# Scaling the attention probabilities on ScalarE, and normalising k on GpSimd

### What is the reference?

```python
q = _rmsnorm(q, q_norm_w)          # q * rsqrt(mean(q*q) + 1e-5) * w, over the head's 128 columns
k = _rmsnorm(k, k_norm_w)
scores = jnp.einsum('bhqd,bhkd->bhqk', q, k) * scale + attention_mask
probs = jax.nn.softmax(scores.astype(jnp.float32), axis=-1)
out = jnp.einsum('bhqk,bhkd->bhqd', probs, v)
x = x + jnp.tanh(g_xattn[0]) * (out.reshape(b, q_len, H * HD) @ Wo.T)
```

### Which lines change?

The scaling of the probabilities in the first attention layer is done on ScalarE, as a copy with a factor per row; VectorE keeps the reciprocal, which it now computes ahead of the next tile's row minimum. The product of k with its inverse root is done on GpSimd, right behind the root. The mean square of q and k is computed on ScalarE, behind the sums of squares, and q's columns of sums, means and roots are doubled, one set for each of the two tiles of a half head. The second attention layer keeps its scaling on VectorE.

```diff
             def inverse_root(H, what, x):
                 n = H * 3 + ROOTS[what, x]
-                src, dst = (q_mean, q_inv) if what == "q" else (k_mean, k_inv)
+                c = slice(4 * x, 4 * x + 4)
+                src, dst = (q_mean[:, c], q_inv[:, c]) if what == "q" else (k_mean, k_inv)
                 pool_inv_root(pool, A[0]["meansq"], made(n), A[0]["inv"], src, dst)
+                if what == "kv":
+                    pool.wait_ge(A[0]["inv"], made(n))
+                    pool.tensor_tensor(kn, kn, k_inv.unsqueeze(2).broadcast_to([P, CT, HD0]), ALU.mult).then_inc(A[0]["kn"], 1)
...
+            def normalise(n, s):                                  # ScalarE
+                act.wait_ge(A[0]["rowinv"], made(n))
+                act.activation(probs0[:, s % 2, :], probs0[:, s % 2, :], ACT.Copy, scale=rowinv[:, s % 4:s % 4 + 1])\
+                   .then_inc(A[0]["probs"], 1)
...
                 if layer == 0 and what in ("q", "kv"):            # project_hi, ScalarE
-                    wait(act, S["meansq"], H * 3 + (x if what == "q" else 2))
-                    sums, first = (q_sum, 0) if what == "q" else (k_sum, 2 * x)
+                    root = H * 3 + (x if what == "q" else 2)
+                    wait(act, S["meansq"], root - 2)
+                    sums, first = (q_sum, 4 * x) if what == "q" else (k_sum, 2 * x)
...
                     last.then_inc(S["pj_act"], 1)
+                    if (what, x) in ROOTS:
+                        act.wait_ge(S["pj_act"], made(n))
+                        wait(act, S["inv"], root - 2)
+                        sums, means = (q_sum[:, 4 * x:4 * x + 4], q_mean[:, 4 * x:4 * x + 4]) if what == "q" else (k_sum, k_mean)
+                        act.activation(means, sums, ACT.Copy, bias=EPS, scale=1.0 / HD0).then_inc(S["meansq"], 1)
...
             def attention(layer, i, prev=True, more=True, current=True):       # ScalarE
                 for s in range(TILES if current else HALF):
                     n = i * TILES + s
+                    if layer == 0 and ((current and s >= 1) or (prev and s < 1)):
+                        normalise(n - 1, s - 1)
                     if current:
                         exponentials(layer, n, s)
...
             def normalise(layer, n, s):                           # VectorE
                 dve.wait_ge(S["exp"], made(n, 2))
                 dve.reciprocal(rowinv[:, col], rowsum[:, col]).then_inc(S["rowinv"], 1)
+                if layer == 0:
+                    return
                 dve.wait_ge(S["rowinv"], made(n))
                 dve.tensor_scalar(probs[:, s % 2, :], probs[:, s % 2, :], rowinv[:, col], None, ALU.mult)\
                    .then_inc(S["probs"], 1)
...
-            def mean_square(sums, dst):                           # VectorE
-                dve.tensor_scalar(dst, sums, 1.0 / HD0, EPS, ALU.mult, ALU.add).then_inc(A[0]["meansq"], 1)
...
-            def normalise_k(H):                                   # VectorE
-                S = A[0]
-                dve.wait_ge(S["inv"], made(H * 3 + 2))
-                dve.tensor_tensor(kn, kn, k_inv.unsqueeze(2).broadcast_to([P, CT, HD0]), ALU.mult).then_inc(S["kn"], 1)
...
             def early(i, s):                                      # VectorE
...
-                if r == 5:
-                    normalise_k(H)
...
             def attention(layer, i, prev=True, more=True, current=True):       # VectorE
                 for s in range(TILES if current else HALF):
                     n = i * TILES + s
+                    if layer == 0 and ((current and s >= 1) or (prev and s < 1)):
+                        normalise(layer, n - 1, s - 1)
                     if current:
                         row_shift(layer, n, s)
                         if layer == 0 and (more or s < HALF):
                             early(i, s)
-                    if (current and s >= 1) or (prev and s < 1):
+                    if layer == 1 and ((current and s >= 1) or (prev and s < 1)):
                         normalise(layer, n - 1, s - 1)
```

More of the change, by code:

```diff
@@ L179, in build @@
         waiter = cols(8)
-        k_sum, q_sum = cols(4), cols(4)
-        k_inv, q_inv = cols(4), cols(4)
-        k_mean, q_mean = cols(4), cols(4)
+        k_sum, q_sum = cols(4), cols(8)
+        k_inv, q_inv = cols(4), cols(8)
+        k_mean, q_mean = cols(4), cols(8)
         shift, rowsum, rowinv = cols(4), cols(4), cols(4)
@@ L1056, in project_hi @@
                 if layer == 0 and what in ("q", "kv"):
-                    wait(act, S["meansq"], H * 3 + (x if what == "q" else 2))
-                    sums, first = (q_sum, 0) if what == "q" else (k_sum, 2 * x)
+                    root = H * 3 + (x if what == "q" else 2)
+                    wait(act, S["meansq"], root - 2)
+                    sums, first = (q_sum, 4 * x) if what == "q" else (k_sum, 2 * x)
                     for r in range(GRP if what == "q" else 2):
                         c = r * HD0 if what == "q" else 2 * r * HD0
-                        to = (first + r) * HD0
+                        to = (first + r) % 4 * HD0
                         last = act.activation(squares[:, to:to + HD0], psum[:, bank, c:c + HD0], ACT.Square,
@@ L1289, in normalise @@
                 S = A[layer]
-                probs = probs0 if layer == 0 else probs1
+                probs = probs1
                 col = slice(s % 4, s % 4 + 1)
@@ L1323, in add_to_x @@
                                          in1=x_sb[:, t % TT, :], op0=ALU.mult, op1=ALU.add).then_inc(S["x_done"], 1)
-            def mean_square(sums, dst):
-                dve.tensor_scalar(dst, sums, 1.0 / HD0, EPS, ALU.mult, ALU.add).then_inc(A[0]["meansq"], 1)
             def project_lo(layer, n, bank, what, x, b, H):
                 S = A[layer]
+                if layer == 0 and what == "q":
+                    return
                 dve.wait_ge(S["pj_act"], made(n))
@@ L1343, in project_lo @@
                     return
-                if what == "q":
-                    mean_square(q_sum, q_mean)
-                    return
                 (lo, src), (hi, _) = projected0(what, x, b, 1, bank), projected0(what, x, b, 0, bank)
@@ L1352, in project_lo @@
                 lo_part(dve, (hi, lo), src).then_inc(S["pj_done"], 1)
-                if what == "kv" and x == 1:
-                    mean_square(k_sum, k_mean)
             def normalise_q(H, x, n, bank):
@@ L1364, in normalise_q @@
                 dve.tensor_tensor(qn.rearrange("p (h n) -> p h n", h=GRP), psum[:, bank, :].rearrange("p (h n) -> p h n", h=GRP),
-                                  q_inv.unsqueeze(2).broadcast_to([P, GRP, HD0]), ALU.mult).then_inc(S["pj_done"], 1)
-            def normalise_k(H):
-                S = A[0]
-                dve.wait_ge(S["inv"], made(H * 3 + 2))
-                dve.tensor_tensor(kn, kn, k_inv.unsqueeze(2).broadcast_to([P, CT, HD0]), ALU.mult).then_inc(S["kn"], 1)
+                                  q_inv[:, 4 * x:4 * x + 4].unsqueeze(2).broadcast_to([P, GRP, HD0]), ALU.mult).then_inc(S["pj_done"], 1)
             def early(i, s):
@@ L1423, in attention_layer @@
                     q0, q1, qT0, qT1, kv0, kv1, kT = all_projections(0)
-                    project_lo(0, *q0, 0)
                     normalise_q(0, 0, q0[0], q0[1])
-                    project_lo(0, *q1, 0)
                     normalise_q(0, 1, q1[0], q1[1])
@@ L1429, in attention_layer @@
                         project_lo(0, *pj, 0)
-                    normalise_k(0)
                     project_lo(0, *kT, 0)
```

### What does the profiler show before the change?

The page is one execution under the profiler, slowest core; times in us unless marked ns, Lnnn a source line. Parts: engine busy times, 40 slices in busy tenths (PEclk is TensorE's granted clock), DMA queues, the critical chain, the costliest instruction groups (busy, mean ns, idle before and its releaser), DMA issues.

```text
span 1339.4 us, 18828 instructions
## 1 busy us (share of the span) xinstructions
PE 1162.4 (87%) x6196; PEld 963.0 (72%) x6196; DVE 891.5 (67%) x1788; ACT 567.0 (42%) x1493; POOL 362.1 (27%) x250
## 2 busy tenths in 40 slices
PE   3778989899898989998778868899999999768998
PEld 2667777787777777786656656778888878556786
DVE  4477777877777778766467783466575666666663
ACT  3354645555454555644232121354454544443100
POOL 3164554726364563611000030011120110003000
PEclk9898989999998989988878988899999999888999
DMA  5021121202021121101131010012010010021000
GB/s 180 1 79 48 50 78 39 70 31 78 31 78 47 47 78 33 53 33 55 49 101 44 0 30 7 10 32 70 24 37 6 23 29 1 22 101 63 1 0 32
DMA packets 27815, 60.08 MB, mean 45 GB/s; under 512 B 3922, under 2 KB 6995, under 8 KB 27764
## 3 DMA queue, kind: packets, MB, share of 16 engines
q1 hardware_dynamic: 27060, 58.88, 13.7%
q10 hardware_dynamic: 704, 0.53, 0.1%
HBM read 51.01 MB, written 8.39 MB: 44 GB/s over the span
## 4 chain that ended last, share of the span: by engine, by line
PE 44%; issue 26%; POOL 15%; DVE 9%; ACT 4%; DMA 1%; POOLq 0%; SPq 0%; ACTq 0%; DVEq 0%
PE psum L216 13%; PE psum L217 12%; PE psum L218 12%; DVE pairs L221 4%; POOL pairs L321 4%; PE psum L703 3%; POOL small L345 3%; POOL plain L451 2%; POOL plain L453 2%; POOL plain L445 2%; ACT pairs L1039 1%; POOL plain L455 1%; POOL pairs L666 1%; PE psum L890 1%; PE psum L844 1%
## 5 line engine op out<-in xcount | busy, mean ns | idle before, releaser
L216 PE MATMUL psum<-pairs 128*128 128x512 f32 (+7 forms) x1584 | 606.1, 383 | 15.6 <-DVE pairs L221 7.1
L217 PE MATMUL psum<-pairs 128*128 128x512 f32 (+7 forms) x1584 | 577.3, 364 | 0.0
L218 PE MATMUL psum<-pairs 128*128 128x512 f32 (+7 forms) x1584 | 576.3, 364 | 0.0
L221 DVE TENSOR_TENSOR pairs<-psum,pairs 128x512 fp32r<-128x512 f32 (+4 forms) x480 | 280.4, 613 | 275.1 <-ACT pairs L1039 191.1
L216 PEld LDWEIGHTS psum<-pairs 128*128 128x128 f32 (+2 forms) x1584 | 303.3, 191 | 69.3 <-issue 14.9
L218 PEld LDWEIGHTS psum<-pairs 128*128 128x128 f32 (+2 forms) x1584 | 301.7, 190 | 49.1
L217 PEld LDWEIGHTS psum<-pairs 128*128 128x128 f32 (+2 forms) x1584 | 304.0, 192 | 39.0
L321 POOL TENSOR_TENSOR pairs<-plain,pairs 128x512 fp32r<-128x512 f32 (+2 forms) x120 | 161.6, 1351 | 427.6 <-ACT pairs L315 427.6
L703 PE MATMUL psum<-ident,plain 128*128 128x128 f32 x896 | 139.8, 285 | 74.2 <-DVE plain L1296 53.7
L345 POOL TENSOR_TENSOR small<-small 128x4 f32<-128x4 f32 (+1 forms) x61 | 61.2, 1004 | 473.6 <-DVE small L1503 252.0
L1027 ACT ACTIVATE plain<-plain,small 128x512 f32<-128x512 f32 x128 | 92.7, 724 | 221.5 <-DVE small L1284 221.5
(11 more groups left out here) (101 smaller groups left out, 871.6 us busy)
## 6 DMA issues: line engine op xcount, KB each, us to landing
plain<-w SPq DMA_DIRECT2D x80, 256.0 KB, 2.6
w_scratch<-plain SPq DMA_DIRECT2D x14, 512.0 KB, 2.6
plain<-w_scratch SPq DMA_DIRECT2D x14, 512.0 KB, 3.2
plain<-w_w SPq DMA_DIRECT2D x14, 512.0 KB, 4.2
plain<-w_qkv SPq DMA_DIRECT2D x24, 192.0 KB, 2.3
plain<-ffn_w SPq DMA_DIRECT2D x14, 256.0 KB, 2.8
plain<-w_o SPq DMA_DIRECT2D x16, 192.0 KB, 2.6
plain<-ctxT SPq DMA_DIRECT2D x4, 512.0 KB, 6.5
```

Source lines behind the costliest of these rows:

```text
L216: pe.matmul(o, a[0], b[0], start=first, stop=False)
L217: pe.matmul(o, a[0], b[1], start=False, stop=False)
L218: return pe.matmul(o, a[1], b[0], start=False, stop=last)
L221: return dve.tensor_tensor(pr[1], src, pr[0].bitcast(F32), ALU.subtract)
```

### How long did it take before?

| what | before |
|---|---|
| time, median of 3 runs (lowest, highest) | 1338.15 us (1335.95, 1341.34) |
| span of the profiled execution (its own time is not listed apart from the three) | 1339.4 us |
| TensorE matmul, weight load (shares overlap) | 1162.4 us (87%), 963.0 us (72%) |
| VectorE | 891.5 us (67%) |
| ScalarE | 567.0 us (42%) |
| GpSimd | 362.1 us (27%) |

### What did the forecast say?

TensorE was taken to bound the first attention layer; 46 us of idle time and 21 us of clock made 67 us at most, two thirds taken as 45 us, giving 1293 us, with 1270 to 1322 us in 8 cases of 10.

### Did it help?

The edit saved 5.0% of the run time.

The changed kernel takes 1272.24 us in the median (1271.54 to 1274.0 us, 4 runs); the kernel before took 1337.05 us beside it (1334.5 to 1341.34 us). The ratio is 0.9499, with a 95% interval from 0.9471 to 0.9528: 64.8 us less. The profiled execution took 1274.0 us, its span is 1272.2 us.

The account below looks back on a forecast made before the run.

Parts of the forecast that it names:

- the wait before the transposes: TensorE's wait for VectorE's scaling in the first attention layer: eight times in 320 us, 24.9 us together, about 3.1 us each.
- the clock would come back with it: TensorE's clock after the idle time costs 4% of some 35 us: 1.4 us per half head, 21 us in all.
- The ceiling of 67 us: Most that could go on TensorE: 15 x 3.1 = 46 us of idle time plus 21 us of clock.
- the deduction of a third for new waits on ScalarE: Two thirds of 67 us taken, 45 us, since new waits on ScalarE would take some back.
- The copy on ScalarE: Scaling of the probabilities as a ScalarE copy, about 0.61 us for each of 128 tiles.
- the k product on GpSimd: A 128x512 operation there took 1.29 us; its reader comes a step later, so expected off the path.
- the 1.78 us of the product and the 1.31 us of the scaling: VectorE's two operations before the transposes, which then start 2.05 us late; the change takes both off VectorE.
- The wait for GpSimd's root: VectorE's wait ahead of multiplying k, claimed to go with the moved operations; no size given.
- The forecast of a slower kernel, 1349 us: ScalarE's copies lie in full on TensorE's path, 78 us against 67 us saved; slower by over 0.5%: 0.07.

### Why was the prediction right, and where it missed?

The main cause of the 64.8 us: in one step of each half head, VectorE's product of k and, behind it, the scaling of the probabilities were held up by GpSimd's operations beside them, and TensorE's transposes waited for the scaling. With nothing changed but one added wait, which keeps GpSimd still behind its root for k until that scaling is done, the kernel takes 1280.8 us against 1339.83 us (ratio 0.9566, interval 0.954 to 0.9592). The change itself has 0.9499, so keeping GpSimd away from that pair gives by itself (1 - 0.9566) / (1 - 0.9499) = 87% as much as the change.

- That the wait before the transposes was nearly all that TensorE lacked: right. It was 24.9 us in 320 us before, and afterwards no transpose of the probabilities waits in the 280 us from 200 us on. TensorE's busy time in the 80 us from 320 us on rose from 73.42 to 79.62 us.
- That the clock would come back with it, worth 4%: right. The granted clock went from 0.96 to 1.00 in that stretch. It was not lost in each half head, as the prediction had it: it fell behind all eight waits of over 4 us, and behind two of the six of about 2 us.
- The ceiling of 67 us (46 us of idle time and 21 us of clock): right in both terms. In the two profiles TensorE's idle time fell by 43.6 us and its busy time, for the same 6196 matmuls, by 23.6 us; 64.8 us were measured between the medians.
- The step that failed is the deduction of a third for new waits on ScalarE, which made 45 us of it and 1293 us of the time. They did not come: from 200 to 480 us no transpose waits for the scaling on ScalarE, and in one step of that stretch it is done 1.2 us before TensorE asks for it. Near the two ends of the first attention layer such waits come to 7.9 us, where the kernel before had 7.5 us of waits for VectorE's scaling, besides its fourteen waits behind the product of k. ScalarE's busy time rose from 42.70 to 62.48 us in 80 us without becoming the limit. The term that should have been small was sized by caution and not by a row; the measured time, 1272.24 us, lies 2 us above the lower end of the range given.
- The copy on ScalarE was priced at 0.61 us and takes 0.73 us in the timeline; the k product on GpSimd was priced at 1.29 us and takes 1.04 us, off the path, as forecast.
- The mechanism was told too simply, and in this the success is partly luck: the change took the pair away from GpSimd's operations without aiming at that. The prediction took the 1.78 us of the product and the 1.31 us of the scaling as their price, so that work had to leave VectorE. Alone they take 0.69 and 0.49 us, as the kernel with GpSimd held back shows. The rest was time in which GpSimd's operations stood in the way, and in every other half head it was more, 2.86 and 2.37 us, with a TensorE wait of 4.19 us. The wait for GpSimd's root, which the prediction also named, was 0.28 us each.
- Moving both operations was more than needed. With the scaling back on VectorE the kernel took 1277.98 us, with the k product back on VectorE 1278.23 us, with both left there and GpSimd held back 1280.8 us. Each breaks the same chain, so the gains do not add. The change has 6 to 9 us over them; its interval, 0.9471 to 0.9528, overlaps with those of the first two (0.9518 to 0.9561 and 0.9517 to 0.9591), so this remainder is not clear of the noise. It was not isolated by a run, and neither was the third move, that of the mean square to ScalarE.
- The forecast of a slower kernel, 1349 us by each tile's copy lying on TensorE's path, did not come near: from 200 to 480 us no transpose waits for a copy.

### What carries over to other kernels?

Where a VectorE operation takes two to five times what the same row takes elsewhere in the trace, look at what GpSimd does at that moment before pricing the operation or moving it: here one added wait on GpSimd, which had time to spare (it was busy for 27% of the span), gave 87% as much as the move of three operations. A stretched operation costs only by what stands behind it in its engine's order, so either keep the critical one from standing behind it, or keep the other engine still for that moment. And when a profile names one wait as nearly all that the bottleneck lacks, and the engines that take the work over have idle time that the rows show, count the whole of it; a deduction needs a row too.

### What did the hardware show?

- The same 128x512 product of two SBUF sources took 0.69 us on VectorE with GpSimd still, 1.75 to 2.86 us beside GpSimd's operations in the kernel before, and 1.04 us on GpSimd. The profile counts the time held up as VectorE's busy time. A subtraction of that shape with one source in PSUM kept its 0.68 us beside a GpSimd operation (at 344.21 us), and none of the 128 row minima of that shape, read from PSUM and SBUF, took more than 693 ns. The Trainium skill, page SBUF — State Buffer, section Who interferes with whom, says that a VectorE instruction with at most one SBUF input, outside the two-port modes, does not contend with GpSimd, and the 0.68 us agree.
- TensorE's granted clock stood at 1.00 (2.4 GHz) or, for a few us, at 0.50 (1.2 GHz); the 0.94 to 0.96 of the stretches of the kernel before are means of the two. There it stood at 0.50 from 345 to 347 us, behind a wait of 4.19 us, and from 307 to 310 us, behind one of 2.05 us. Of the fourteen waits behind the product of k, the eight of 4.12 to 4.71 us were each followed by such a fall; of the six of 2.04 or 2.05 us two were (those that ended at 305.16 and 381.17 us), and four were not. A 128x512 matmul took 0.63 us at the lower level (at 345.68 us) and 0.39 us at the higher (at 339.08 us). With one of the two operations put back on VectorE the longest wait from 200 to 480 us was 1.2 us, and the granted clock was 1.00 in every stretch from 160 to 480 us.
